# Keys and values of an attention stage made one stage earlier, and another order at both ends of the stage

## The diff under test

`phase_experts` makes keys and values of all 16 batches. TensorE makes those of 7 batches after the matmuls of the routing's prefix sums, of one more ahead of each later chunk of the one-hot matmuls, and the rest behind them, into four PSUM banks that the experts use later. The bias of the values comes in as a matmul with a row of ones (`bv_both`, prepared by GpSimd in the first phase). ScalarE spreads each batch over heads with four copies for the keys (a mask as scale, the masked bias as bias) and two for the values, ahead of the split of the first experts' weights, and SyncE stores both to device memory (`kd_d`, `vm_d`). In SBUF `fc1_hi` has one buffer instead of two, and the weights of keys and values share memory with the experts' output tiles. The routing reads `total` from PSUM instead of a copy.

`phase_heads` loads keys and values back. Its gathers take their addresses from `slot_own` and wait for neither copies nor parameters, whose preparation moves behind the first batch's normalization. The first scores stand at place 7.1 instead of 7.4. In the last four steps (`last`, `last_from`) some parts have other places.

```diff
-def unrolled(eng, stages, n):
-
-    parts = [(place, -k, i, part) for k, stage in enumerate(stages) for i, (place, part) in enumerate(stage)]
-    parts.sort(key=lambda x: x[:3])
+def unrolled(eng, stages, n, last=None, last_from=0):
+
     for s in range(n + len(stages) - 1):
+        now = last if last and s >= last_from else {}
+        parts = [(now.get(place, place), -k, i, part) for k, stage in enumerate(stages) for i, (place, part) in enumerate(stage)]
+        parts.sort(key=lambda x: x[:3])
         for _, k, _, part in parts:
             if 0 <= s + k < n:
...
+    KV_FIRST = 7
...
         def used(c):
...
+            def load_context(b):
+                wait(sp, ct_ld[b % 3], b // 3 * 16)
+                wait(sp, kv_ps, b - 2)
+                sp.dma_start(ct[b % 3][:], a["ctx_t"][b]).then_inc(ct_ld[b % 3], 16)
+
+            def store_kv(b):
+                sp.wait_ge(k_done, (b + 1) * DC * HPR)
+                sp.dma_start(kd_d[b], kd[b % 2][:]).then_inc(k_st[b % 2], 16)
+                sp.wait_ge(v_done, (b + 1) * 2)
+                sp.dma_start(vm_d[b], vm[b % 2][:]).then_inc(v_st[b % 2], 16)
+
+            for dst, src in ((bk[:], a["bk"]), (wk, a["wk_t"]), (wv, a["wv_t"])):
+                sp.dma_start(dst, src).then_inc(kv_par, 16)
+            for b in range(3):
+                load_context(b)
+            load_up(At(0, 0, 0))
+            load_down(At(0, 0, 0))
+            for b in range(BATCH):
+                if b + 3 < BATCH:
+                    load_context(b + 3)
...
         @block.tensor
         def _(pe):
+            def keys_values(b):
+
+                if b == 0:
+                    pe.wait_ge(kv_par, 3 * 16)
+                pe.wait_ge(ct_ld[b % 3], (b // 3 + 1) * 16)
+                wait(pe, k_done, (b - 3) * DC * HPR)
+                wait(pe, v_done, (b - 3) * 2)
+                to = kv_bank(b)
+                for o in range(DC):
+                    for k in range(DC):
+                        pe.matmul(to[:, o * CTX:(o + 1) * CTX], wk[:, k, o * P:(o + 1) * P], ct[b % 3][:, k, :],
+                                  start=k == 0, stop=k == DC - 1)
+                pe.matmul(to[0:CTX, D:2 * D], ones_two[:, 0:CTX], bv_both[:], start=True, stop=False)
+                for k in range(DC):
+                    mm = pe.matmul(to[0:CTX, D:2 * D], ct[b % 3][:, k, :], wv[:, k, :], start=False, stop=k == DC - 1)
+                mm.then_inc(kv_ps, 1)
+
             pe.wait_ge(s_hot, 1)
             pe.matmul(ps_y[0][:], tri_bf[:], hot_bf[:], start=True, stop=True)
             pe.matmul(ps_y[1][:], ones_bf[:], hot_bf[:], start=True, stop=True).then_inc(s_pre, 1)
...
             for c in range(NT // CHUNK):
+                if c:
+                    keys_values(KV_FIRST + c - 1)
                 pe.wait_ge(s_row, 3)
                 pe.wait_ge(s_oh, (c + 1) * CHUNK)
...
                                    start=c == 0 and n == 0, stop=c == NT // CHUNK - 1 and n == CHUNK - 1)
                 mm.then_inc(s_tok, 1)
+
+            for b in range(KV_FIRST + NT // CHUNK - 1, BATCH):
+                keys_values(b)
             def turn(c):
...
+            def keys(b):
+
+                act.wait_ge(kv_ps, b + 1)
+                wait(act, k_st[b % 2], b // 2 * 16)
+                for o in range(DC):
+                    for h in range(HPR):
+                        act.activation(kd[b % 2][:, o, h, :], kv_bank(b)[:, o * CTX:(o + 1) * CTX], ACT.Identity,
+                                       bias=bkm[:, o, h:h + 1], scale=kmask[:, h:h + 1]).then_inc(k_done, 1)
+
+            def values(b):
+                wait(act, v_st[b % 2], b // 2 * 16)
+                for odd in range(2):
+                    act.activation(vm[b % 2][:, odd::2, odd * HD:(odd + 1) * HD],
+                                   kv_bank(b)[0:CTX, D:2 * D].rearrange("p (h x) -> p h x", x=HD)[:, odd::2, :],
+                                   ACT.Copy).then_inc(v_done, 1)
+
+            act.wait_ge(kv_prep, 3 + 2)
+            for b in range(KV_FIRST - 2):
+                keys(b)
+                values(b)
+            act.wait_ge(s_is, 1)
+            act.activation(in_hi[:, :, 1, :], is_hi, ACT.Copy, scale=consts[:, K_P:K_P + 1]).then_inc(s_row, 1)
+            for b in range(KV_FIRST - 2, BATCH):
+                keys(b)
+                values(b)
             for k in range(DC):
                 split_up(k)(At(0, 0, 0))
...
                 step(ve.tensor_tensor(hot[:, k], hot[:, k], wide(valid[:, k, :], E0), ALU.mult))
             ve.tensor_copy(hot_bf[:], hot[:].rearrange("p k t e -> p (k t e)")).then_inc(s_hot, 1)
+            for i in range(2):
+                ve.memset(vm[i][:], 0.0).then_inc(kv_prep, 1)
+            ve.wait_ge(kv_par, 3 * 16)
+            ve.wait_ge(kv_prep, 1)
+            for o in range(DC):
+                ve.tensor_scalar(bkm[:, o, :], kmask[:], bk[:, o:o + 1], None, ALU.mult).then_inc(kv_prep, 1)
             ve.wait_ge(s_pre, 1)
             ve.wait_ge(s_own, 2)
-            link(ve.tensor_copy(total[:], ps_y[1][:]))
+            total = ps_y[1]
             for e in range(E0):
...
-            def load(t):
-                wait_apart(sp, loaded[t.p], t.h * 16, gate)
-                wait_apart(sp, S["k_ps"], t.n - 1, gate)
-                wait_apart(sp, S["v_ps"], t.n - 1, gate)
-                sp.dma_start(ct[t.p][:], a["ctx_t"][bass.ds(t.n, 1)].rearrange("a p k j -> (a p) k j")).then_inc(loaded[t.p], 16)
+            def load_keys(t):
+                wait(sp, k_in[t.p], t.h * 16)
+                wait(sp, S["s_ps"], (t.n - 1) * NG)
+                sp.dma_start(kd[t.p][:], kd_d[t.n]).then_inc(k_in[t.p], 16)
+
+            def load_values(t):
+                wait(sp, v_in[t.p], t.h * 16)
+                wait(sp, S["o_ps"], t.n - 1)
+                sp.dma_start(vm[t.p][:], vm_d[t.n]).then_inc(v_in[t.p], 16)
...
             def gather(t):
-                pool.wait_ge(S["yi_done"], (t.n + 1) * 2)
                 wait(pool, S["mixed"], (t.n - 1) * NC)
-                apart(pool, gate)
+                wait(pool, yin[t.p], t.h * NC * 16)
                 for c in range(NC):
+                    s, k = c // TOP0, c % TOP0
                     pool.indirect_dma_start(yg[t.p][:, c, :], None, y0_d,
-                                            bass.IndirectOffsetOnAxis(ap=slots[t.p][:, c:c + 1], axis=0)
+                                            bass.IndirectOffsetOnAxis(ap=slot_own[:, t.n * HALVES + s, k:k + 1], axis=0)
                                             ).then_inc(yin[t.p], 16)
...
             def inverse_sums(t):
                 pe.wait_ge(S["recx_done"], t.n + 1)
-                later = min(t.n + 2, BATCH)
-                wait(pe, S["kd_done"], later * DC)
-                wait(pe, S["v_done"], later * 2)
+                wait(pe, S["ot_done"], t.n)
...
             def queries(o):
                 def part(t):
                     pe.wait_ge(S["xt_sb"], t.n + 1)
+                    if t.n == 0 and o == 0:
+                        pe.wait_ge(S["par"], 7 * 16)
+                        pe.wait_ge(S["prep"], PREP)
                     for k in range(DC):
...
             unrolled(pe, [[],
                            [],
-                           [(1.3, turn_x), (3.3, queries(0)), (4.3, queries(1)), (4.5, keys), (5.4, values), (7.4, scores(0))],
+                           [(1.3, turn_x), (3.3, queries(0)), (4.3, queries(1)), (7.1, scores(0))],
                            [(0.2, scores(2)), (3.1, scores(4)), (5.0, scores(6))] + placed(turn, (1, 2, 3, 4, 5.2, 6, 7)),
                            [(0, turn(NG - 1)), (1.2, attend(0)), (2.2, attend(1)), (2.4, inverse_sums), (6.3, project(0)),
                             (7.2, project(1))],
                            [(6.2, turn_x3)],
-                           [(0.4, gates), (5.6, prefix)]], BATCH)
+                           [(0.4, gates), (5.6, prefix)]], BATCH,
+                     last={6.3: 5.0, 7.2: 5.1}, last_from=BATCH + 3)
         @block.scalar
         def _(act):
             act.preload_act_table_set("natural_log_exp_and_others")
...
-            unrolled(ve, [[(0.05, pick)],
+            unrolled(ve, [[],
                            [(1.6, mix(0)), (2.6, mix(1)), (3.6, mix_done), (4.5, first_norm_var), (6.5, first_norm_a),
-                            (6.6, first_norm_b), (6.7, first_norm_c), (7.5, first_normed)],
-                           [(6.2, spread_k(0)), (6.3, spread_k(1)), (6.4, values), (7.9, peaks(0))],
+                            (6.6, first_norm_b), (6.7, first_norm_c), (7.5, first_normed), (7.6, prepare)],
+                           [(7.9, peaks(0))],
                            placed(lambda n: peaks(n + 1), range(7)),
                            [(1.1, inverse), (1.2, inverse_spread), (3.4, attended)],
...
                            [(1.3, gates), (1.4, gate_score), (2.2, biased), (2.3, largest), (2.4, places), (2.5, experts),
```

(116 more changed lines are left out.)

67 lines of the change are left out of this document (31 added, 36 removed).

## What the kernel has to compute

```python
# x (16, 256, 256), ctx (16, 120, 256), float32
x = x + xattn0(layernorm(x), ctx)              # bi-attention, W_qv
x = x + moe0(layernorm(x))                     # 8 experts, top 2, capacity; exact gelu
# the stage that the change is about:
q = layernorm(x)
Q = q @ Wq.T + bq;  K = ctx @ Wk.T + bk;  V = ctx @ Wv.T + bv      # 16 heads of 16
A = softmax(causal(Q @ K.T / 4))                                   # (16, 16, 256, 120)
x = x + (A @ V) @ Wo.T + bo
x = x + moe1(layernorm(x))                     # 32 experts, top 4, capacity, and a shared expert
```

## The kernel as it stood

| | |
|---|---|
| median of 3 runs | 1145.94 us |
| the profiled execution: its own time, its span | 1152.54 us, 1150.2 us |
| busy over the span | PE 884.6, DVE 850.0, ACT 581.8, POOL 421.0 us |
| first routing | about 265 to 311 us |
| attention stage: TensorE idle at its start | about 546 to 571 us |
| attention stage: steady part, last steps | about 590 to 910 us, 910 to 960 us |
| a store of 272 KB, from issue to landing (median) | 2.8 us |

### One profiled run, no edit

The page is one execution under the profiler, slowest core; times in us unless marked ns, Lnnn a source line. Parts: engine busy times, 40 slices in busy tenths (PEclk is TensorE's granted clock), DMA queues, the critical chain, the costliest instruction groups (busy, mean ns, idle before and its releaser), DMA issues. The chain is left out here.

```text
span 1150.2 us, 22299 instructions
## 1 busy us (share of the span) xinstructions
PE 884.6 (77%) x6258; PEld 735.8 (64%) x6258; DVE 850.0 (74%) x2731; ACT 581.8 (51%) x1928; POOL 421.0 (37%) x371
## 2 busy tenths in 40 slices
PE   2888888871399999999079999999999832988810
PEld 1677666760299999999056666666666522877700
DVE  4888999876578888886446889989898762665625
ACT  2444444432144444442058989989889701766600
POOL 2333333320301111120222156566463453777740
PEclk9888999895599999999579999999999955999965
DMA  6233444413223444430311132222220002899879
GB/s 217 79 127 119 159 159 159 134 67 119 83 61 128 129 129 129 129 129 29 92 46 38 38 99 72 58 60 50 53 47 14 21 23 81 195 177 184 149 152 331
DMA packets 96771, 122.62 MB, mean 107 GB/s; under 512 B 15493, under 2 KB 83316, under 8 KB 94500
## 3 DMA queue, kind: packets, MB, share of 16 engines
q1 hardware_dynamic: 71972, 91.27, 24.8%
q0 software_dynamic: 20352, 26.01, 11.5%
q10 hardware_dynamic: 4352, 4.20, 1.0%
HBM read 69.23 MB, written 57.67 MB: 110 GB/s over the span
## 5 line engine op out<-in xcount | busy, mean ns | idle before, releaser
L1533 ACT ACTIVATE h_pr<-h_ps_s,h_mx 128x120 f32<-128x120 f32 x512 | 178.9, 374 | 34.2 <-DVE h_mx L1725 33.1
L1325 POOL DMA_INDIRECT rows_d<-h_row,h_dest x128 | 128.7, 1006 | 137.1 <-DVE h_dest L1869 101.1
L1995 POOL DMA_INDIRECT sums_d<-m_yo,m_tok x64 | 102.5, 1601 | 43.0 <-ACT m_yo L2078 17.5
L1533 ACT ACTIVATION_READ_ACCUMULATOR h_pr<-h_ps_s,h_mx 128x1 f32 x512 | 112.6, 220 | 0.0
L898 POOL DMA_INDIRECT e_xg_all<-xn_d,e_tok_of x40 | 43.4, 1085 | 187.6 <-DVE e_yo L1161 144.7
L1725 DVE TENSOR_REDUCE h_mx<-h_ps_s 128x4 f32<-128x480 f32 x128 | 81.1, 646 | 38.2 <-PE h_ps_s L1397 37.9
L1008 ACT ACTIVATE e_hid_all<-e_ps_f,e_b 128x616 f32<-128x616 f32 x64 | 49.8, 778 | 90.0 <-PE e_ps_f L939 53.7
L1314 POOL DMA_INDIRECT h_yg<-y_d,h_slots x64 | 62.4, 975 | 84.2 <-DVE h_wts L1582 63.5
L954 PE MATMUL e_ps_y<-e_fc_hi,e_hid_hi 128*128 128x256 f32 (+1 forms) x320 | 92.3, 288 | 0.5 <-DVE e_fc_lo L1122 0.5
L1409 PE MATMUL h_ps_p<-consts,h_pr 128*120 128x128 f32 x512 | 81.0, 281 | 12.7 <-ACT h_pt L1543 11.9
L954 PE MATMUL e_ps_y<-e_fc_hi,e_hid_lo 128*128 128x256 f32 (+1 forms) x320 | 89.4, 279 | 0.0
(11 more groups left out here) (296 smaller groups left out, 2669.9 us busy)
## 6 DMA issues: line engine op xcount, KB each, us to landing
e_fc<-in_fc_t SPq DMA_DIRECT2D x16, 1024.0 KB
rows_d<-a_empty_rows SPq DMA_DIRECT2D x32, 272.0 KB, 2.8
sums_d<-a_zeros SPq DMA_DIRECT2D x34, 256.0 KB, 3.3
m_xr<-rows_d SPq DMA_DIRECT2D x32, 272.0 KB, 3.5
m_part<-sums_d SPq DMA_DIRECT2D x32, 256.0 KB, 6.5
m_w<-in_moe_w SPq DMA_DIRECT2D x32, 192.0 KB, 3.7
y_d<-e_yo SPq DMA_DIRECT2D x40, 128.0 KB, 1.7
a_x_in<-in_x SPq DMA_DIRECT2D x16, 256.0 KB, 2.8
```

The source lines that it names most:

```text
L1325: pool.indirect_dma_start(rows_d, bass.IndirectOffsetOnAxis(ap=dest[t.n % 3][:, n:n + 1], axis=0), row[t.n % 3][:, n // TOP1, :], None, bo ...
L1533: act.activation(pr[n % 4][:, h, :], ps_s[n % 4][:, h * CTX:(h + 1) * CTX], ACT.Exp, bias=mx[n % 4][:, h:h + 1], accum_out=sums[t.p][:, s, ...
L1995: pool.indirect_dma_start(sums_d[t.p], bass.IndirectOffsetOnAxis(ap=tok[t.q][:, c:c + 1], axis=0), yo[t.q][:, c, :], None, compute_op=ALU. ...
```

## On the chip

Slower: a run takes 3.5% more time than it did.

The changed kernel takes 1186.12 us, the median of 4 runs (1184.67 to 1194.63), beside 1147.14 us for the kernel before in the same comparison: ratio 1.0348, 95% interval 1.0284 to 1.0412. It is slower by 3.5%, where 1123 us was forecast.

A forecast was written before the change was run, and what follows sets the result against it. The prediction took TensorE to bound the steady attention loop; -20 (loop) - 8 (first gathers) - 3 (last steps) + 8 (routing) = -23 us gave 1123 us, range 1107 to 1138.

The forecast's parts named there:

- TensorE bounds the loop: Steady attention loop: TensorE, busy 95.89 of 100 us, sets the period; keys and values take 2.1 us a batch of it.
- the forecast period of 19.3 us: Attention loop after the change: TensorE needs 17.8 us a batch, ScalarE 18.2; waits between engines bring it to 19.3 us.
- The saving of 1.4 us a batch: Attention loop: a batch goes from 20.7 to 19.3 us, saving 20 us over some 15 batches.
- the half clock in the routing: Experts' routing: TensorE is idle there at half clock, so the matmuls of keys and values fit.
- The first gathers: Start of the attention stage: they need only the routing's result, so about 8 us come off.
- The last steps: End of the attention stage: another order in a chain of short steps saves about 3 us.
- The price in the routing: Experts' routing: ScalarE's six copies a batch end at 311 to 320 us, delaying the first weights' split; 8 us charged.
- the forecast 2.2 to 2.8 us: Experts' routing: ScalarE's six copies at 0.37 us take 2.2 us a batch; stores with two buffers may stretch it to 2.8.
- The way to the other side: Routing at 4.5 us a batch loses about 35 us, attention near 20.2 us, only 19 us back: 1162 us; slower 0.07.

## Review

### Why the prediction was wrong

The prediction was 1123 us (1107 to 1138), faster with a chance of 0.87; the kernel took 1186.12 us, ratio 1.0348 (1.0284 to 1.0412). The main cause: the matmuls of keys and values were not on the path that sets the attention loop's period. They filled the time in which TensorE waits for ScalarE's copies. Taken out, they left a hole of 1.7 us in each batch; right behind it the granted clock fell from 1.00 to 0.50 (2.4 to 1.2 GHz) for almost 7 us, and in those stood the projection, the transposes and the first scores; ScalarE waits for the last two. A batch went from 21.0 to 23.9 us. Two runs show it from either side. With spare matmuls of the same shapes put back in the old places, their results unread, the changed kernel took 1151.75 us and the batch 21.0 us. With the matmuls of keys and of values cut to one of 8 columns each in the kernel before, from the third batch on, and nothing else changed, that kernel took 1187.61 us and the batch 23.9 us. That it is the clock and not the idle time shows where only half of the spare matmuls were put back: each batch had the same hole of 1.0 us, those at full clock took 21.0 us, and those with a little over 3 us at half clock 22.6 us.

- **"TensorE bounds the loop", from its 95.89 of 100 us busy: this is the step that failed.** A busy share tells how full an engine is, not that the period ends on it. The Trainium skill, "Trainium Kernel Development and Optimization", section "Performance Expectations", calls matmul busy time a bad metric of the distance to the roofline (the chip's peak), because matmuls are pipelined, and names the busy share of weight loads as a good one. By that one the trace agrees that TensorE was not full: its weight loads are busy 67.06 us in the same 100 us. What bounds the loop the runs told. With half of the spare matmuls TensorE was busy 19.27 us a batch and with all of them 20.27 us, and at full clock the batch took 21.0 us with either. VectorE's work fell as well, from 18.90 us a batch in the kernel before to 17.81 us, and the batch kept its 21.0 us. ScalarE alone had the same work throughout, 18.5 us, and some 2.2 us of waits with it: before, 1.88 us for the first scores and 0.35 us for the gates. TensorE holds this chain up only there; keys and values stood elsewhere, ahead of transposes that wait for ScalarE's copies. So the forecast period of 19.3 us, ScalarE's 18.2 us of work and a little for waits, was too short: the waits are what makes it 21.0. That the chain through ScalarE sets the period is read from the timelines; no run changed ScalarE's work.
- **The saving of 1.4 us a batch, 20 us in all, became a loss of 2.9 us a batch, 37.5 us over the stage, its ends included.** The forecast took the loop's matmuls at full clock and left TensorE idle for part of each batch without asking what that does to the clock. It asked about the half clock in the routing only. The Trainium skill, "TensorE: Matmul & The Clock Gate", Part 1, says that "the default state is throttled, and activity releases the throttle"; its section "A second HAM failure mode: psum-queue depth-cycling" tells of a kernel whose short idle times between groups of matmuls make the clock swing. This trace agrees: in one batch, 0.50 after 1.7 us and 0.5 us of idle time, and 1.00 again at 812 us after 6 us filled with work.
- **The first gathers, forecast at 8 us: right.** From the experts' last matmul to the first transpose of x it is 20.4 us, 27.7 before, and the first gather is issued 5.2 us behind that matmul where it was 15.7 us.
- **The last steps, forecast at 3 us: right in kind and size.** With the old order put back the last three steps took 39.7 us, with the new one 37.1: 2.6 us less. The earlier first scores bring nothing in the loop: with them back in the old place a batch takes 23.9 us as well, and at full clock it is 21.0 us with the new place (and spare matmuls), 21.0 to 21.1 with the old. ScalarE's waits only move: 1.01 us for the scores and 1.27 us for the gates in place of 1.88 and 0.35 us.
- **The price in the routing, charged at 8 us: right in mechanism, too small.** The stretch from the last router matmul to the first expert matmul grew by 12.9 us. ScalarE's copies run from 271.7 to 313.5 us, 2.6 us a batch, inside the forecast 2.2 to 2.8 us (begun near 273 us these end at 308 to 318 us, not at 311 to 320 us as the forecast has it). A copy of the keys takes 0.45 us, not 0.37, one of the values 0.29 us, and some wait for the stores of the batch two before. The waits of the changed kernel in 262 to 325 us (waiter, releaser: total us, times, longest):
```profile
DVE e_fc_lo L1228 <- ACT e_fc_hi L1064: 18.6, 1, 18.6
...
ACT e_kd L1073 <- DMA kd_d<-e_kd: 8.5, 9, 1.4
...
PE e_ps_x L1017 <- DVE e_xt_lo L1253: 7.5, 2, 6.9
```
  VectorE stands 18.6 us at the low half of the experts' first weights, which ScalarE splits behind its last copy, and the longest wait of TensorE's transposes for VectorE is 6.9 us. The forecast had the weights split late, but not the work queued behind them on VectorE, for which the transposes wait. That these orders make up the 12.9 us is read from the trace; no run changed them.
- **The way to the other side was named with the right sign in one part only.** It had the routing stretched to 4.5 us a batch and the loop still a little shorter; the routing went at 2.6 us and the loop grew.

The 37.5 us of the attention stage and the 12.9 us of the routing, less 7.3 us of the first gathers, are 43.1 us. The span grew by only 32.5 us since the first phase (7.1 us) and the rest behind the attention (3.2 us) were shorter, which the forecast had not claimed and no trace puts down to the change.

With the loop repaired by spare matmuls the changed kernel stands level with the one before (1.0026). In its profile the first gathers come 7.0 us sooner and the attention stage, last steps included, is 5.6 us shorter than in the kernel before; the routing spends that again, 14.2 us longer.

### What to carry to other kernels

Before work is taken from TensorE, look in its timeline at what stands right behind that work: if that waits for another engine, the work is a filling; here its removal gained nothing and opened a hole that cost the clock. Neither the largest busy share nor the fewest waits named the bound of this pipelined loop: in a batch of 21.0 us TensorE was idle 0.7 us, VectorE 2.1 us and ScalarE 2.4 us, yet TensorE with 1 us less and VectorE with 1.1 us less to do left the period as it was. A run that takes a little work from one engine, read in batches at the same clock, tells it. When a kernel with less work in a stage is slower there and every engine is less busy, look at the granted clock by single microseconds.
